# A small transfer of row maxima issued by ScalarE instead of SyncE in a ViT layer

## What was changed

The function `place_max` and its two calls leave SyncE's program. ScalarE now issues the same transfer (same source, same place, same semaphore) at the end of `copy_maxT`, after waiting until its own copy has been written. Nothing else differs.

```
-            def place_max(b):
-                sp.wait_ge(nmaxT_copied, b + 1)
-                place = TOKENS * b % QRING
-                sp.dma_start(qkT[31:128:32, 0:GROUPS, place:place + TOKENS], nmaxT[:, b % 2, :])\
-                    .then_inc(nmax_placed[b % 2], 16)
...
-                for b in at(NMAX_AT, 2 * s - 1):
-                    place_max(b)
...
-                for b in at(NMAX_AT, 2 * s):
-                    place_max(b)
...
                 act.activation(nmaxT[:, b % 2, :], turn[0:HEADS, bank_of["nmaxT", b], 0:TOKENS], ACT.Copy).then_inc(nmaxT_copied, 1)
+                place = TOKENS * b % QRING
+                act.wait_ge(nmaxT_copied, b + 1)
+                act.dma_start(qkT[31:128:32, 0:GROUPS, place:place + TOKENS], nmaxT[:, b % 2, :])\
+                    .then_inc(nmax_placed[b % 2], 16)
```

## The program it belongs to

```
q, k, v = map(to_heads, (q, k, v))
q = _rope(q * scale); k = _rope(k)
attn = jnp.einsum('bhid,bhjd->bhij', q, k)
attn = jax.nn.softmax(attn, axis=-1)
out = jnp.einsum('bhij,bhjd->bhid', attn, v)
...
h = h + _L0_attn_ref(_layernorm(h, axis=-1), ...)
h = h + _L0_ffn_ref(_layernorm(h, axis=-1), ...)
```

## Where the time went without the edit

| what | value |
|---|---|
| time, median of 3 runs | 1213.88 us (1212.98 to 1213.99) |
| profiled execution, its own time | 1212.84 us |
| its span | 1211.0 us |
| TensorE (PE) busy | 1167.1 us, 96% |
| VectorE (DVE) busy | 960.5 us, 79% |
| ScalarE (ACT) busy | 870.5 us, 72% |
| GpSimd (POOL) busy | 892.4 us, 74% |
| granted TensorE clock | 0.996 of full speed |
| TensorE's share of the chain that ended last | 89% |

### Profiler output for the unedited kernel

How to read it: one execution, slowest core, us unless ns; L and a number is a source line. 1 busy time by engine, 2 the same in 40 slices (tenths; PEclk the granted TensorE clock), 3 DMA queues, 4 the chain that set the end, 5 groups by cost and what they waited for, 6 DMA issues and landing times.

```text
span 1211.0 us, 36796 instructions
## 1 busy us (share of the span) xinstructions
PE 1167.1 (96%) x12229; PEld 833.6 (69%) x12229; DVE 960.5 (79%) x2335; ACT 870.5 (72%) x1736; POOL 892.4 (74%) x1605
## 2 busy tenths in 40 slices
PE   7789999999999999999999999999999999999887
PEld 6566776776776776776776776776776766766556
DVE  3455787888888888888788888888888878888886
ACT  1235678777777777777777777777777787777786
POOL 3855688877777787777787777877777787776454
PEclk9999999999999999999999999999999999999999
DMA  8434443443434344344434433344343443322110
GB/s 223 128 92 112 110 116 94 119 122 93 117 97 122 109 124 111 100 130 113 124 89 118 119 103 108 93 127 117 109 120 94 123 123 108 92 81 66 42 50 30
DMA packets 203607, 129.18 MB, mean 107 GB/s; under 512 B 57115, under 2 KB 202720, under 8 KB 203328
## 3 DMA queue, kind: packets, MB, share of 16 engines
q1 hardware_dynamic: 201384, 125.25, 37.7%
q10 hardware_dynamic: 2040, 1.60, 0.5%
HBM read 66.57 MB, written 10.70 MB: 64 GB/s over the span
## 4 chain that ended last, share of the span: by engine, by line
PE 89%; DVE 4%; ACT 2%; DMA 1%; issue 1%; POOL 1%; SPq 0%; POOLq 0%; ACTq 0%; DVEq 0%
PE turn L556 17%; PE score L614 13%; PE turn L636 11%; PE turn L574 11%; PE turn L665 7%; PE score L594 6%; PE turn L623 5%; PE turn L644 4%; PE turn L582 3%; DVE nmax L947 2%; PE turn L683 2%; PE turn L645 2%; PE turn L566 2%; PE turn L673 2%; PE turn L538 2%
## 5 line engine op out<-in xcount | busy, mean ns | idle before, releaser
L947 DVE TENSOR_REDUCE nmax<-score 99x8 f32<-99x1584 f32 x192 | 347.3, 1809 | 161.8 <-PE score L594 161.7
L765 ACT ACTIVATE prob<-score 99x1584 f32<-99x1584 f32 x192 | 286.6, 1493 | 89.5 <-PE score L614 89.1
L556 PE MATMUL turn<-wlin,xp 128*128 128x192 f32 x1188 | 226.3, 342 | 7.9 <-DMA xp<-in_x 7.9
L556 PEld LDWEIGHTS turn<-wlin,xp 128*128 128x128 f32 x1188 | 197.2, 195 | 17.8 <-issue 8.5
L614 PE MATMUL score<-qkT 32*99 32x198 f32 x3072 | 178.7, 347 | 7.7 <-DVE nmax L947 7.7
L636 PE MATMUL turn<-prob,vaug 99*32 99x198 f32 x3072 | 167.5, 337 | 0.0
L1134 POOL TENSOR_TENSOR yg<-early,gout 128x512 f32<-128x512 f32 x99 | 125.9, 1271 | 38.0 <-ACT yr L829 32.7
L574 PE MATMUL turn<-wqkv,xT 96*128 96x384 f32 x396 | 151.9, 506 | 0.0
L614 PEld LDWEIGHTS score<-qkT 32*99 32x99 f32 x3072 | 115.9, 160 | 50.2 <-issue 41.2
L788 ACT ACTIVATE xiT<-turn 96x256 bf16<-96x256 bf16 x99 | 37.6, 380 | 124.0 <-PE turn L654 123.8
L636 PEld LDWEIGHTS turn<-prob,vaug 99*32 99x32 f32 x3072 | 80.7, 109 | 63.1 <-issue 36.7
(11 more groups left out here) (94 smaller groups left out, 2401.4 us busy)
## 6 DMA issues: line engine op xcount, KB each, us to landing
xp<-in_x SPq DMA_DIRECT2D x63, 588.0 KB, 4.7
qkT<-qkd SPq DMA_DIRECT2D x84, 192.0 KB, 2.4
tab<-joined SPq DMA_DIRECT2D x98, 112.0 KB, 2.4
orec<-rden_kept SPq DMA_DIRECT2D x192, 49.5 KB
out<-h SPq DMA_DIRECT2D x99, 96.0 KB, 2.3
onum<-osb SPq DMA_DIRECT2D x64, 99.0 KB, 2.6
vaug<-vt SPq DMA_DIRECT2D x30, 148.5 KB
onum<-osb SPq DMA_DIRECT2D x64, 49.5 KB, 2.1
```

The lines of the kernel that those rows point to most:

```text
L556: last = pe.matmul(turn[:, k, 0:D], xp[:, c, place:place + TILE], wlin[:, c, :], start=(c == 0), stop=(c == KC - 1))
L765: act.activation(prob[:, :, 4 * g:4 * g + 4, :].rearrange("p t r n -> p r t n"), score[0:TT, :, 0:2 * TOKENS].rearrange("p r (t n) -> p r ...
L947: dve.tensor_reduce(nmax[:, b % 2, :, g:HEADS:GROUPS].rearrange("p t r -> p r t"), score[0:TT, :, 0:2 * TOKENS].rearrange("p r (t n) -> p ...
```

## Timing with the edit

The kernel needs nearly the same time, 0.27% more.

The kernel with the change takes 1217.11 us as a median of 20 runs (1215.11 to 1223.09), the kernel before 1213.86 us, also of 20 (1212.46 to 1216.35). The ratio is 1.0027 with a 95% interval of 1.0019 to 1.0035: slower by 0.27%, about 3.3 us. The forecast was 1214.2 us, with no change beyond 0.2% as the likeliest outcome.

A forecast was written before the change was run, and what follows sets the result against it. TensorE, busy for 96% of the span, was taken to bound the kernel. At most 2 us gained through SyncE and ScalarE's delay, about 0, perhaps +1 us on the path, gave 1214.2 us, range 1210 to 1220 us.

The forecast's parts named there:

- TensorE bounds the kernel: Ahead of TensorE's second scores, waits of 7.7 us all end with VectorE's row maximum; earlier maxima remove nothing.
- the relief of SyncE: SyncE loses 64 issues, 38 us, and 71.6 us of waiting; at most 2 us gained from earlier `qkT` pieces.
- The size of the hold: On ScalarE, issue plus wait for its own copy: 0.7 to 0.85 us per image, 45 to 54 us in all.
- the first half of a step absorbs it: Behind copy and `yi`, ScalarE waits 1.29 us for TensorE's transposes; the delay of 0.7 to 0.85 us fits.
- the one for the second half: ScalarE's tanh waits 0.60 us for TensorE and the next exponential another 0.44 us; the delay mostly fits.
- The way to a slower kernel that was named: If ScalarE is held 1.3 us, TensorE's transposes of `yi` lose about 0.2 us in some 32 images: about 1221 us.

## Looking back

### Why the prediction was right in its range and wrong in its sum

The main cause: in the 29 images whose copy of the maxima stands in the second half of a step, ScalarE's wait for its own copy and the issue (0.54 us) hold it for 0.76 us ahead of its copies of `qk` and `qkT`. Those copies give TensorE back the banks of PSUM, the memory that it writes to. In six steps the feed-forward matmuls take the bank of the copy of `qkT`, which had 0.36 us to spare, and lose 0.41 to 0.43 us each, 2.55 us in all. Fourteen steps lose 0.04 to 0.06 us each, and the last image loses about 1 us, since ScalarE's tanh, and with it VectorE's gated product, comes late. That is the trace of one execution, which lost 4.57 us; the medians lie 3.25 us apart. With the issue put behind the copy of `qkT` in those 29 images, the six waits were gone and the time was that of the kernel before (ratio 0.9999, 0.9987 to 1.0011, against 1.0027); the last image still lost 0.93 us in the trace.

Point by point:

- That TensorE bounds the kernel and never waits for this transfer was right: its waits ahead of the second scores are 7.7 us in 13 places before and after.
- That the relief of SyncE brings at most 2 us was right: with all 64 issues on ScalarE, and none of them ahead of the two copies, the time was that of before. Its 71.6 us of waiting for the copy went into other waits: for the reciprocals from 118.8 to 172.4 us, for the second scores from 33.2 to 90.0 us.
- The size of the hold, put at 0.7 to 0.85 us, was right: 0.76 us.
- That the first half of a step absorbs it was right. With only those 35 issues on ScalarE the ratio was 1.0009 (0.9994 to 1.0024), and ScalarE's wait ahead of its copy of `xiT`, the turned inputs of the feed-forward block, fell from 123.8 to 99.2 us.
- The step that failed is the one for the second half: "the tanh waits 0.60 us for TensorE and the next exponential another 0.44 us", so the delay fits and the sum is about 0, perhaps +1 us. The prediction summed ScalarE's own idle time and passed over the work that lies between the issue and that idle time. The copy of `qkT` is there, and had 0.36 us until TensorE needed its bank, which is less than 0.76. With only those 29 issues on ScalarE the ratio was 1.0048 (1.0026 to 1.0070); all of the loss is there. The 0.44 us is not among the rows that the prediction names, but is in the trace of the kernel before:

```profile
630.64 1.49 ACT L765 ACTIVATE prob<-score 99x1584 f32<-99x1584 f32 x1 [0.44 <-PE score L614]
```

- The way to a slower kernel that was named, a hold of 1.3 us that reaches TensorE's transposes of `yi` in the first half, did not come about. `yi` had 1.09 us to spare at the place that was read (645.62 to 646.71), the hold there is 0.77 us (0.98 against 0.21 us from copy to `yi`), and those issues cost nothing that the runs show. The kernel became slower by another way.

The range, 1210 to 1220 us, held the time because it had been left wide, not because the sum was right; that is luck. The outcome that came, slower by over 0.2%, had been given 0.30, and no change 0.55. That neither the transfer nor its queue is the main cause was shown with all transfers left to SyncE and a useless copy of 12 x 720 elements put behind ScalarE's copy of the maxima in those 29 images: it made waits in the same six steps, which lost 0.30 to 0.33 us each.

What stays open, in part, are the fourteen small losses. By the kernel's order of banks, the feed-forward matmuls of all fourteen steps take the bank of the copy of `qk`. At one of them they start at 664.76 us, 0.14 us behind the end of that copy (664.13 + 0.49), and 0.15 us is what they need behind the copy of `qkT`; that reads as the same wait for another bank. Counted from the copy of the maxima, the copy of `qk` ends at 1.46 to 1.48 us in these steps, and the matmuls start at 1.61 to 1.63 instead of 1.56 us. With the useless copy, which held ScalarE a little less, it ended at 1.37 to 1.38 us, they started at 1.55 to 1.57 us, and the small losses were not there. Five further steps take that bank and lose under 0.02 us; why they lose less is not shown, and no run moved the issue between the two copies.

### What to carry to other kernels

Before work is put on an engine that has idle time, look at each operation between the new work and the idle time that is to absorb it, and ask who waits for its result, or for the buffer that it frees, and how long it has. The slack is the smallest of these, not the engine's own wait. An issue that must wait for an operation of its own engine is best put a few operations further on, where the wait has long been met; here two operations further on were enough.

### What the runs showed of the hardware

An issue on ScalarE doesn't always cost ScalarE its length. Right behind the copy that it waits for, ScalarE idles 0.67 us, and its next copy starts 0.76 us later than before. Two copies further on, the issue (627.63 to 628.17) runs while the copies of `qk` and `qkT` do, and the sum of squares starts 1.15 us behind the copy of the maxima (628.28 - 627.13) against 0.96 us before (627.27 - 626.31): 0.19 us for the same 0.54 us of issue. So the hold reads as the price of an issue behind a wait that is not yet met, with nothing running beside it, and not of the issue as such.

The 64 transfers went from one queue to another with all their packets: q1 fell from 201384 to 200360 and q10 rose from 2040 to 3064, 1024 = 64 x 16. The Trainium skill, page DMA: Bandwidth & Descriptors, section Issuing engines are not separate DMA queues, says that transfers of all issuing engines end up on the same 16 DMA engines, so that a second issuing engine saves sequencer time only. The runs agree as far as they go: the issue time moved, 0.598 us each off SyncE and 0.541 onto ScalarE, and with all 64 transfers on the other queue, but their issues behind both copies, the time was that of before (ratio 0.9999).

The granted clock can differ for the same work. With the useless copy it fell to 0.50 (1.2 GHz) from 1130 to 1139 us of the profiled execution, and the kernel before kept 1.00 there. Ahead of the fall TensorE had done the same in both, 1.7 us apart: it was busy for 7.83 and 7.85 us of ten, and a wait of 1.70 us for the exponentials ended at 1128.39 and 1126.71 us. What tipped it was not settled; it cost 3.96 us, more than the effect under study, so a time alone would have misled here.
